# Values matmuls of two attention steps in one block, with four ring banks and three score banks

### What does this kernel compute?

```python
xn = _layernorm(x)
q, k, v = lora(xn, Wq, Aq, Bq), lora(xn, Wk, Ak, Bk), lora(xn, Wv, Av, Bv)   # 16 heads of 16
s = einsum('bhqd,bhkd->bhqk', q, k) / sqrt(16) + slopes * (i - j) + causal_mask
o = einsum('bhqk,bhkd->bhqd', softmax(s), v)
x = x + o @ Wp.T + fp4_linear(silu(fp4_linear(xn, w_gate)) * fp4_linear(xn, w_up), w_down)
```

### What was edited?

The values of two steps are multiplied in one block, at each even step, for the two steps before it. PSUM is divided anew: the ring takes a fourth bank (5), and the scores rotate through three (0, 1, 4), so that a score waits for the exponential three scores back (`exps_due`) instead of four. The plan's model charges the values to even steps. The maxima run 92 chunks ahead instead of 88, and their negatives are turned five items after the group's last maximum instead of seven. The wait for `hq_copied` ahead of the attention and a bank of the output projection follow the new division.

```diff
--- before.py
+++ after.py
@@ -79,10 +79,11 @@
           for g in range(GROUPS) for h in range(HPU) for t in range(g * TPG, (g + 1) * TPG) for c in range(g + 1)]
 NCHUNK = len(CHUNKS)
 GROUP_END = [max(q for q, (t, *_) in enumerate(CHUNKS) if t // TPG == g) for g in range(GROUPS)]
-FIRST_LEAD, LEAD = 84, 88
+FIRST_LEAD, LEAD = 84, 92
 EARLY_CHUNKS, EARLY_FROM, EARLY_PLACES = 68, 5, (1, 2, 3)
-NEG_LAG = 7
-RING = 3
+NEG_LAG = 5
+RING = 4
+SCORE_BANKS = 3
 PROB_BUFFERS = 4
 LOAD_AFTER = ("neg", 0, 2)
 
@@ -133,6 +134,11 @@
         self.banks.append(self.vector)
 
 
+def values_ns(i):
+
+    return 0 if i % 2 else (WIDTH[i - 2] + WIDTH[i - 1]) * 4 / 2.4 + 240
+
+
 def unit_plan(unit, ring):
 
     first, last = unit == 0, unit == UNITS - 1
@@ -144,7 +150,7 @@
     out, q = [[[] for _ in range(HPU + 1)] for _ in STEPS], 0
     for i in range(NSTEP):
         for h in range(HPU + 1):
-            ring.now += WIDTH[(i + 1) % NSTEP] / 2.4 if h < HPU else WIDTH[i - 1] * 4 / 2.4 + 240
+            ring.now += WIDTH[(i + 1) % NSTEP] / 2.4 if h < HPU else values_ns(i)
             if h == 1 and i in turns:
                 out[i][h].append(turns[i])
                 ring.fill("heads", 0)
@@ -198,6 +204,20 @@
 def ring_slot(n, j):
 
     return ((len(LEAD_PLAN) if isinstance(n, int) and n == 0 else RING_BASE) + j) % RING
+
+
+def score_slot(step, h):
+
+    return (step * HPU + h) % SCORE_BANKS
+
+
+def exps_due(n, step, h):
+
+    m = step * HPU + h
+    if m >= SCORE_BANKS:
+        return n * NSTEP * HPU + m - SCORE_BANKS + 1
+    last = max(q for q in range(NSTEP * HPU) if q % SCORE_BANKS == m)
+    return (n - 1) * NSTEP * HPU + last + 1
 
 
 def heads_item(n, plan, group, ahead=0):
@@ -314,7 +334,7 @@
         turn_ps, hid_a, hid_b, qk_ps = bank[:, 4, :], bank[:, 5, :], bank[:, 6, 0:2 * P], bank[:, 7, :]
         down_ps, v_ps = bank[:, 6, 256:512], bank[:, 1, HIDDEN - 512:HIDDEN - 512 + E]
 
-        ring_ps, score_ps, val_ps = [bank[:, b, :] for b in (2, 3, 7)], [bank[:, b, :] for b in (0, 1, 4, 5)], bank[:, 6, :]
+        ring_ps, score_ps, val_ps = [bank[:, b, :] for b in (2, 3, 7, 5)], [bank[:, b, :] for b in (0, 1, 4)], bank[:, 6, :]
 
 
         w_in = {w: sem(f"w_in_{w}") for w in w_names}
@@ -877,10 +897,10 @@
                 off = P * max(0, kb - TPG * g)
                 if kb == 0 and h == 0:
                     pe.wait_ge(neg_loaded[g], 48 * (n + 1))
-                if not isinstance(n, int) or n * NSTEP + step >= 1:
-
-                    pe.wait_ge(exped, (n * NSTEP + step - 1) * HPU + h + 1)
-                last = nc.tensor.matmul(score_ps[h][:, off:GROUP], k_t[i][0:ROWS_EXP, h, kb * P:(kb + 1) * P],
+                if not isinstance(n, int) or exps_due(n, step, h) >= 1:
+
+                    pe.wait_ge(exped, exps_due(n, step, h))
+                last = nc.tensor.matmul(score_ps[score_slot(step, h)][:, off:GROUP], k_t[i][0:ROWS_EXP, h, kb * P:(kb + 1) * P],
                                         q_t[i][0:ROWS_EXP, h, g * GROUP + off:(g + 1) * GROUP], start=True, stop=True)
                 last.then_inc(scored, 1)
 
@@ -911,10 +931,12 @@
                 for step, at in enumerate(plan):
 
                     for h in range(HPU + 1):
-                        if h == HPU and step >= 1:
-                            weigh_values(n, i, step - 1)
-                        elif h == HPU and carry:
-                            weigh_values(n - 1, 1 - i, NSTEP - 1)
+                        if h == HPU and step % 2 == 0:
+                            for old in (step - 2, step - 1):
+                                if old >= 0:
+                                    weigh_values(n, i, old)
+                                elif carry:
+                                    weigh_values(n - 1, 1 - i, old + NSTEP)
                         elif h == HPU:
                             pass
                         elif step + 1 < NSTEP:
@@ -943,9 +965,10 @@
             for ring, (_, _, what) in enumerate(LEAD_PLAN):
                 if ring == LEAD_TURN:
                     turn_hq(TILES - 1)
+                if ring == RING - 1:
+
+                    pe.wait_ge(hq_copied, TILES)
                 if ring == LEAD_DOWN:
-
-                    pe.wait_ge(hq_copied, TILES)
                     scores(0, 0, 0, HPU - 1)
                 if ring >= LEAD_DOWN:
                     for c in range(2 * (ring - LEAD_DOWN), min(HC, 2 * (ring - LEAD_DOWN) + 2)):
@@ -957,7 +980,8 @@
                 unit(2 * k + 1, k, 1, PLAN, False)
                 unit(2 * k + 2, k + 1, 0, PLAN, False)
             unit(UNITS - 1, UNITS // 2 - 1, 1, PLAN_LAST, True)
-            weigh_values(UNITS - 1, 1, NSTEP - 1)
+            for step in (NSTEP - 2, NSTEP - 1):
+                weigh_values(UNITS - 1, 1, step)
 
 
             def turn_out(s, i, r):
@@ -975,7 +999,7 @@
 
                     pe.wait_ge(y_done, s - 1)
                 for c in range(EC):
-                    last = nc.tensor.matmul(bank[:, 4 + i, 0:E], o_in_t[i][:, c * P:(c + 1) * P], wp_t[:, c, :], start=(c == 0), stop=(c == EC - 1))
+                    last = nc.tensor.matmul(bank[:, 4 + 2 * i, 0:E], o_in_t[i][:, c * P:(c + 1) * P], wp_t[:, c, :], start=(c == 0), stop=(c == EC - 1))
                 last.then_inc(proj_done, 1)
 
 
@@ -1122,7 +1146,7 @@
                 off = P * max(0, kb - TPG * g)
                 for h in range(lo, hi):
                     act.wait_ge(scored, (n * NSTEP + step) * HPU + h + 1)
-                    nc.scalar.activation(probs[step % PROB_BUFFERS][:, h, off:GROUP], score_ps[h][:, off:GROUP], ACT.Exp).then_inc(exped, 1)
+                    nc.scalar.activation(probs[step % PROB_BUFFERS][:, h, off:GROUP], score_ps[score_slot(step, h)][:, off:GROUP], ACT.Exp).then_inc(exped, 1)
 
             def copy_heads(n, g, plan):
 
@@ -1436,7 +1460,7 @@
             def finish(s, i):
                 dve.wait_ge(proj_done, s + 1)
                 xs = x_all[:, ds(s * E, E)]
-                V.tensor_tensor(xs, xs, bank[:, 4 + i, 0:E], ALU.add).then_inc(y_done, 1)
+                V.tensor_tensor(xs, xs, bank[:, 4 + 2 * i, 0:E], ALU.add).then_inc(y_done, 1)
 
             with dve.Fori(0, TILES // 2) as k:
                 for i in range(2):
```

### Where does the old version spend its time?

One profiled execution on the slowest core, in us unless ns is written; L12 is line 12 of the kernel. 1 busy time (PEld: TensorE's weight loads), 2 busy tenths in 40 slices (PEclk: granted clock), 3 DMA queues, 4 the chain that ended last, 5 costly groups with the idle time before them and its releaser, 6 DMA issues.

```text
span 1318.1 us, 26463 instructions
## 1 busy us (share of the span) xinstructions
PE 1265.1 (96%) x7524; PEld 620.3 (47%) x7524; DVE 1095.0 (83%) x2677; ACT 808.7 (61%) x1761; POOL 306.5 (23%) x440
## 2 busy tenths in 40 slices
PE   6799999999998999999999999999999999999998
PEld 4577777777775333333333333333333333333237
DVE  7979998989888798888898788888878889889403
ACT  2454454454444577776776676777767677667782
POOL 4634444433441111101101111021010111111112
PEclk9999999999999899999999999999989999999999
DMA  7022221211111260070080052034008007000003
GB/s 227 12 48 54 61 55 34 57 37 37 37 37 25 29 73 2 13 89 2 2 100 3 3 70 32 2 44 58 2 3 100 2 2 93 9 2 2 1 1 127
DMA packets 74488, 52.40 MB, mean 40 GB/s; under 512 B 54398, under 2 KB 68502, under 8 KB 74350
## 3 DMA queue, kind: packets, MB, share of 16 engines
q1 hardware_dynamic: 74350, 50.69, 22.7%
HBM read 33.51 MB, written 16.78 MB: 38 GB/s over the span
## 4 chain that ended last, share of the span: by engine, by line
PE 86%; DVE 8%; issue 2%; ACT 2%; POOL 1%; DMA 0%; SPq 0%; DVEq 0%; POOLq 0%; ACTq 0%
PE bank L905 20%; PE bank L854 19%; PE bank L883 17%; PE bank L731 10%; PE bank L763 6%; PE bank L724 4%; PE bank L978 2%; PE bank L716 2%; PE bank L757 1%; PE bank L871 1%; DVE bank L1304 1%; DVE chunk_max L1299 1%; PE bank L786 1%; ACT arena L1125 1%; PE bank L862 1%
## 5 line engine op out<-in xcount | busy, mean ns | idle before, releaser
L1299 DVE TENSOR_REDUCE chunk_max<-bank 128x1 f32<-128x512 f32 x768 | 500.7, 684 | 62.6 <-PE bank L854 61.0
L1125 ACT ACTIVATE arena<-bank 128x512 f32<-128x512 f32 (+1 forms) x640 | 318.0, 581 | 145.4 <-PE bank L883 145.3
L854 PE MATMUL bank<-arena 99*128 99x512 bf16 (+3 forms) x1212 | 349.5, 355 | 2.8 <-DVE chunk_max L1299 1.6
L883 PE MATMUL bank<-arena 102*128 102x512 bf16 (+3 forms) x1280 | 339.1, 351 | 7.4 <-issue 3.1
L1304 DVE CUSTOM_DVE_ANT_0 bank<-bank,mask_row 128x128 f32<-128x128 f32 (+3 forms) x512 | 248.5, 496 | 37.9 <-PE bank L854 37.5
L854 PEld LDWEIGHTS bank<-arena 99*128 99x128 bf16 x1212 | 97.8, 97 | 326.3 <-DVE chunk_max L1299 160.4
L883 PEld LDWEIGHTS bank<-arena 102*128 102x128 bf16 x1280 | 120.1, 98 | 112.3 <-ACT arena L1125 17.2
L1125 ACT ACTIVATE w_rest<-bank 128x512 f32<-128x512 f32 (+1 forms) x320 | 127.4, 473 | 66.5 <-PE bank L883 65.7
L905 PE MATMUL bank<-arena 128*32 128x512 f32 (+1 forms) x1280 | 165.2, 588 | 1.0 <-ACT o_t L1135 0.6
L731 PE MATMUL bank<-w_gate_up,arena 128*128 128x512 f32 (+1 forms) x512 | 161.9, 460 | 0.0
L1125 ACT ACTIVATE w_gate_up<-bank 128x512 f32<-128x512 f32 (+1 forms) x320 | 139.7, 535 | 35.6 <-PE bank L883 35.2
(11 more groups left out here) (127 smaller groups left out, 1381.4 us busy)
## 6 DMA issues: line engine op xcount, KB each, us to landing
arena<-qk_scratch SPq DMA_DIRECT2D x84, 256.0 KB
qk_scratch<-arena SPq DMA_DIRECT2D x96, 128.0 KB, 2.2
out_dram<-x_all SPq DMA_DIRECT2D x8, 512.0 KB, 2.9
arena<-qk_scratch SPq DMA_DIRECT2D x48, 64.0 KB, 3.0
x_all<-in_L_attn_x_dram SPq DMA_DIRECT2D x1, 2304.0 KB, 14.5
x_all<-in_L_attn_x_dram SPq DMA_DIRECT2D x1, 1536.0 KB, 10.2
arena<-neg_rows SPq DMA_DIRECT2D x96, 4.0 KB
arena<-alibi_dram SPq DMA_DIRECT2D x8, 96.0 KB
```

What stands on the lines that cost most here:

```text
L854: nc.tensor.matmul(ring_ps[slot][:, 0:keys], q_t[i][0:ROWS_MAX, h, t * P:(t + 1) * P], k_t[i][0:ROWS_MAX, h, c * GROUP:c * GROUP + keys], ...
L883: last = nc.tensor.matmul(score_ps[h][:, off:GROUP], k_t[i][0:ROWS_EXP, h, kb * P:(kb + 1) * P], q_t[i][0:ROWS_EXP, h, g * GROUP + off:(g ...
L1125: nc.scalar.activation(probs[step % PROB_BUFFERS][:, h, off:GROUP], score_ps[h][:, off:GROUP], ACT.Exp).then_inc(exped, 1)
L1299: V.tensor_reduce(dst, scores[:, 0:keys], AX.X, ALU.max).then_inc(taken, 1)
```

### How fast was the old version?

| what | value |
|---|---|
| median of 3 runs | 1317.85 us (1313.79 to 1318.43) |
| the profiled execution's own time | 1319.83 us |
| its span in the profile | 1318.1 us |
| TensorE (PE) busy in the span | 1265.1 us, 96% |
| VectorE (DVE) busy | 1095.0 us, 83% |
| ScalarE (ACT) busy | 808.7 us, 61% |
| GpSimd (POOL) busy | 306.5 us, 23% |
| granted TensorE clock, mean | 0.988 of full speed |

### What was expected?

The prediction took the attention stage to be set by what TensorE issues, VectorE close behind. Saving 0.15 us for each of 160 pairs of steps, 24 us, gave 1318 - 24 = 1294 us, range 1274 to 1319 us.

### Did it help?

Slower: a run takes 6.9% more time than it did.

The changed kernel takes 1408.05 us (median of 4 runs, 1407.25 to 1410.24) against 1317.78 us: the ratio is 1.0686, 95% interval 1.0663 to 1.0709, 90 us slower. Its profiled span is 1408.5 us, with a mean granted clock of 0.981 (0.988 before). The clock is not the reason: a later run of the kernel before had 0.979 and took 1319.55 us.

What follows compares the result with a forecast made beforehand.

Steps and rivals of the forecast that it cites:

- two blocks in one save about 0.15 us a pair: Attention stage: joining two values blocks saves an estimated 0.15 us for each of 160 pairs of steps, 24 us.
- the prediction had 5.43: Attention stage: a new pair of full steps takes 2 x 2.79 - 0.15 = 5.43 us.
- The step that failed: Attention stage: TensorE hardly waits today, so the 24 us saving was subtracted whole from 1318 us.
- its other side: Attention stage: three exponentials run dry during the 1.9 us block; 0.3 us wait a pair, 48 us, about 1342 us; slower 0.17.
- The fourth ring bank: Attention stage: lets VectorE go on through the longer block, four reductions 2.7 us against about 1.9 us; little time gained.
- the other suspect: Attention stage: TensorE waits for negatives turned after five items, not seven; alternative source of the 0.3 us a pair, 48 us.
- the next limit: Attention stage: VectorE close behind TensorE, busy 104.6 of 120 us, needing 5.5 us for eight chunks of two full steps.

### Why was the prediction wrong?

The main cause: too few scores are stored for the longer block, in an order that delays the next score. In the changed kernel at most three scores can be stored when a double values block of 1.85 us begins; in the pair of steps that was read (from 889.88 us on), ScalarE was through with them 0.81 us later and then idle for 2.27 us, while TensorE first finished the block and then four maxima (0.97 us) before it issued another score. After the first few, each score waits for an exponential, about 0.5 us each. A pair of steps takes 6.19 us so, against 5.58 us for two steps before, and the kernel 1408 instead of 1318 us.

The runs show both parts. The order: with the same instructions, but one maximum behind each score instead of four behind the block, the kernel took 1342.2 us. The wait for ScalarE: with part of the exponentials cut to half their columns, which leaves out part of the softmax, it took 1368.5 us, while the same cut left the kernel before at 1317.2 us. The stored scores: at the end of the last unit no maxima are left, and two steps there take 3.93 us before, 4.80 us with three score banks and single blocks, 4.72 us with four score banks and double blocks, and 5.21 us with three score banks and double blocks. So the missing bank and the longer block each add to the wait; elsewhere in a unit their parts were not told apart. The changed order with a fourth score bank was not tried.

Point by point:

- That two blocks in one save about 0.15 us a pair was right: a block of one step took 1.00 us, one of two steps 1.85 us. Where nothing else stood in the chain (the rearranged order) the pair that was read took 5.47 us (others of full width, between 624 and 647 us, 5.33 to 5.89), and the prediction had 5.43.
- The step that failed is the next one: that TensorE, which hardly waited before, would go on not waiting, so that the saving could simply be subtracted (24 us, to 1294). With four score banks and a block of 1.00 us, scores were there in time: ScalarE was idle now and then, but TensorE hardly ever waited for it. With three banks and a block of 1.85 us, ScalarE went from 2% to 12% of the chain that ended last, and issue, for which the profile shows no wait, from 2% to 8%; in the pair that was read the issue pieces lie inside ScalarE's unbroken work on eight exponentials.
- The prediction named this very mechanism as its other side, three exponentials that run dry during the block, but it priced it at 0.3 us a pair (1342 us), gave slower a chance of 0.17, and ended its range at 1319 us. It added up ScalarE's work in a pair (eight exponentials, 4.8 of 5.4 us) as if it could be packed; the sum itself was too large, since exponentials overlap and eight of them took 4.02 us in the pair that was read, yet that pair took 6.19 us, 0.76 us more than the 5.43 us forecast. What counts is the loop: block, then all that TensorE issues before the next score, then the exponentials that could not be stored. Where no maxima are left, at the end of the last unit, this loop is 1.85 us of block, 0.34 us of score, 2.56 us for five exponentials and 0.39 us of score, with the hand-overs 5.21 us, against 3.93 us for two steps before: 1.28 us lost a pair, not 0.3. The maxima between block and score come on top elsewhere, and the prediction did not look at where the plan puts them.
- The fourth ring bank was forecast to bring little. It was taken from the scores, and the two together brought a loss: with the new banks alone, single blocks and the order of before, the kernel took 1384.1 us. The double block alone, with the banks and the order of before, took 1378.4 us, with TensorE waiting for ring banks (VectorE 18% of the chain, 8% before). Each half of the change costs about 60 us in the order that it finds; both together 90 us. Why they do not simply add up was not tried apart.
- That the negated maxima are turned five items after the last maximum instead of seven was the other suspect. It is not the main cause: the rearranged kernel keeps it and is 66 us faster, and in the changed kernel TensorE and its weight loads sat idle ahead of the 120 matmuls that turn them for 14.6 us in all, against 15.2 us in the kernel before. The five items and the longer lead were not tried by themselves.
- VectorE, which the prediction took for the next limit, fell from 104.6 to 94.1 us of 120. Its extra waits follow from the delay of the scores: with the exponentials cut and its own work unchanged, it was busy for 489.8 us of 600 instead of 467.8.

What stays open: the rearranged kernel is still 23 us behind the kernel before. Between the two traces, 20 us apart (spans of 1338.0 and 1318.1 us), the copies of the values bank show where: 7.4 us in the first unit after its first copy, 5.9 us in the next six units and 6.5 us in the last one, whose end, from the last copy but one to the last, takes 35.6 us against 27.5 us. The causes were not tried one by one; the plan leaves twelve ring items for the last step of a unit, and the chain shows TensorE waiting for ring banks there.

The Trainium skill (Perfetto Trace Analysis, Identifying the Most-Contended Engine) says that the matmul busy share is not a good measure of how close a kernel is to roofline, because matmuls are pipelined. The trace agrees: TensorE was 96% busy in the kernel before and 94% in one that is 90 us slower. The same page of the Trainium skill (Perfetto Trace Analysis, Optimization Strategy) says that a gap which repeats over a stretch on the engine that should be saturated can mean too little SBUF or PSUM for the next tile. This trace agrees: at the end of the last unit ScalarE, never idle there before, was idle for 5.94 of 28.00 us, 1.19 us for a score in each of the two pairs that were read.

### What carries over to other kernels?

When a producer issues in order and a consumer empties its banks, compare the consumer's stored work (banks times the time for one) with the longest time in which the producer issues nothing for it: the whole block plus everything that stands before the next item. Here three exponentials of about 0.5 us stood against 1.85 us of block and 0.97 us of maxima, and the sum of each engine's work said nothing about it. In the step that was read of the kernel before it was four exponentials against 1.00 us of block and 0.70 us of maxima. Banks times the time for one is an upper bound: in the changed kernel only 0.81 us of work was left when the block began, and with four banks the double block still cost 0.79 us a pair where no maxima stood behind it (4.72 against 3.93 us). Before a bank is moved from one ring to another, read in the trace which of the two rings is stored up when the long block begins, and put the first item of the starved ring directly behind the block.

### What did the runs show of the hardware?

Two values blocks back to back cost 1.85 us and single ones 1.00 us each, so joining two float32 blocks of four heads between bf16 matmuls saved about 0.15 us in these rows. Exponentials overlap on ScalarE: in the pair that was read they begin 0.48 us apart (893.93, 894.40 and 894.88 us), while one lasts 0.62 us (mean 619 ns over 512 of them), so the mean time of one counts too much when it is added up. The pieces of issue between them (0.32 and 0.31 us) are therefore no hand-over between engines. Where TensorE and ScalarE do wait for each other, at the end of the last unit, the chain shows 0.02 us of issue from a score to its exponential and 0.05 us from an exponential to the score that waits for its bank.
